# Gathering raw rows for the first edge loop before the table exists, with a gather ring of twice the depth, and `p` computed inside the edge loops

## The chip, the cores and the metric

One core of a Trainium2 chip runs the program. The time is the device time of one execution in microseconds; the median of three executions is compared. Five engines work beside each other and wait for each other by semaphores: TensorE (PE), VectorE (DVE), ScalarE (ACT), GpSimd (POOL) and SyncE (SP, which only issues DMAs here).

## The reference

A graph layer over 6250 nodes with 128 features and 106250 edges that are sorted by `dst`:

```python
h = jnp.maximum(_layernorm(x, axis=-1), 0.0)
msgs = h[edge_dst] @ Wd + h[edge_src] @ Ws + edge_weight[:, None] * ww[None, :] + bm
agg = jax.ops.segment_max(msgs, edge_dst, num_segments=n)     # 0 where a node has no edge
hidden = jax.nn.relu(h @ W1a + agg @ W1b + b1)
x = x + hidden @ W2 + b2
```

The call passes `src` and `dst` in the order `edge_src`, `edge_dst`. All edges of a segment share `h[edge_dst] @ Wd + bm`, so this part can be added after the maximum.

## The kernel before, in words

Nodes stand in 49 tiles of 128, in seven groups of seven (`TG`, `NTG`). Edges stand as 128 chunks (one a partition) of 832 columns; a loop handles 32 columns, in 8 slots of 4 (`SLOTS`, `G`), and there are 26 loops (`LOOPS`).

**Table.** For each group of node tiles DVE computes the statistics (`stats_group`, `rstd_group`), POOL normalizes six of seven tiles (L393) and ACT the seventh (L458), PE turns them (L922), ACT takes the Relu out of PSUM (L469), PE projects with `ws` (L934), ACT copies the result (L477) and SP stores it to `q_tab` in HBM (L300), and the turned `h` to `hT` (L295).

**Pieces and p.** PE projects all tiles a second time, in another layout (`t_group`, L953). ACT and DVE split the result into three bfloat16 pieces (L498, L645, L504, L652), which stay in SBUF. Between these groups PE computes `p = h @ Wd` (`p_group`, L966), and DVE adds the bias `bm` into `pm` (`take_p`, L657). Then ACT and DVE compute `rise`, `rise_hi` and `rise_lo` from `dst` (L516 to L520, L670, L727).

**Edge loops.** The source rows of seven of the eight slots come by indirect DMAs that POOL issues, one for each column of 128 edges (L405), into the ring `gath`, which holds one loop. The gather into a slot waits until DVE has read that slot in the loop before. The rows of slot 6 (`PS`) of loops 1 to 25 come from PE: ACT makes one-hot columns from `src` for each node tile (L540, a ring of 14), PE multiplies them with the three pieces (L1021, 49 tiles x 3 in a loop), ACT copies the sum to `gath` (`keep_columns`, L529), and PE turns it (`turn_columns`, L998) in the next loop at tile 3. DVE adds `edge_weight * ww` (`message`, L754) and takes the running maximum (`maximum`, L764); a factor `keep` restarts it at a new node. SP stores each slot to `m_tab` (L335).

Beside this, loops 4 to 20 of PE carry three chunk rows each (`chunk_row`, L985 to L989), by which DVE counts (`count_row`, L739) where the last edge of each node stands (`last_i`). A row waits for the count of the row before last. From loop 21 ACT multiplies `pm` with the mask `has` (L547), ten tiles a loop.

**Update.** Once all of `m_tab` is stored, POOL gathers the last running maximum of each node (L432). A carry between chunks is computed by PE and DVE (L1028, L844, L1030), and groups of four tiles go through `agg`, the hidden layer and the output (L867 to L853).

The order on each engine is the order in which the program is written: an instruction that waits holds everything behind it on its engine.

## Time and profile before

| | |
|---|---|
| median of three executions | 1034.29 us (1034.03 to 1035.38) |
| profiled execution | 1034.94 us, its span 1033.1 us |
| busy: PE, DVE, ACT, POOL | 958.8 (93%), 627.2 (61%), 864.0 (84%), 760.8 (74%) |
| mean granted clock of PE | 0.975 |
| gathers from the table (L405) | 732, busy 692.5 us, mean 946 ns |
| one-hots on ACT (L540) | 1225, busy 789.9 us, mean 718 ns |
| one-hot matmuls on PE (L1021) | 3675 |
| normalizations on POOL (L393) | 40, busy 19.0 us |

A busy share is an average over stages with different limits. PE's matmuls are pipelined and their ends are modelled, so 93% is not PE at its peak. POOL's issue gaps of 0.3 us between two gathers are not in its busy time.

### The profile page before, as it was taken

How to read it: one execution, taken by the hardware profiler on the slowest of the kernel's cores; microseconds unless marked ns; L12 is line 12 of the kernel's file. 1: busy time of each engine (PE TensorE's matmuls, PEld its weight loads, DVE VectorE, ACT ScalarE, POOL GpSimd, SP SyncE). 2: the span in 40 equal slices, each digit the busy share in tenths (PEclk: the TensorE clock that was granted, in tenths of full speed). 3: DMA queues.
4: the chain of work that ended last, by engine and by line, in shares of the span. 5: the costliest groups of instructions: out<-in, count | busy, mean ns of one | idle time of the engine just before them, and what ended most of it. 6: DMA issues, size and time to landing. Idle time of an engine off the chain costs nothing.

```text
span 1033.1 us, 17488 instructions
## 1 busy us (share of the span) xinstructions
PE 958.8 (93%) x4719; PEld 481.2 (47%) x4719; DVE 627.2 (61%) x2145; ACT 864.0 (84%) x1372; POOL 760.8 (74%) x839
## 2 busy tenths in 40 slices
PE   7759999999999999999999999999999999993687
PEld 6644444444444444444444444444444444441455
DVE  7479754666566656655665666566655554555575
ACT  4449999999999999999999998989999999991122
POOL 6577777777777777777777777777777777777674
PEclk9989999999999999999999999999999999996799
DMA  7623443433344344434443344344334433433232
GB/s 270 237 62 125 155 123 115 125 124 119 110 132 127 103 124 125 127 107 128 123 125 105 123 135 122 106 125 124 120 116 126 125 111 117 125 116 111 70 105 97
DMA packets 65921, 128.23 MB, mean 124 GB/s; under 512 B 17648, under 2 KB 18800, under 8 KB 65856
## 3 DMA queue, kind: packets, MB, share of 16 engines
q1 hardware_dynamic: 40576, 76.04, 20.3%
q0 software_dynamic: 24992, 51.23, 19.2%
q8 instruction: 36, 0.59, 0.2%
q14 instruction: 29, 0.24, 0.1%
q10 hardware_dynamic: 288, 0.13, 0.1%
HBM read 63.18 MB, written 60.95 MB: 120 GB/s over the span
## 4 chain that ended last, share of the span: by engine, by line
POOL 48%; issue 20%; DMA 12%; DVE 10%; ACT 5%; PE 2%; DVEq 2%; POOLq 0%; SPq 0%
POOL gath L405 44%; DMA gath<-q_tab,src_idx 10%; DVE ps L754 4%; ACT hots L540 4%; DVE runm L764 3%; POOL gath L432 3%; DMA gath<-m_tab,last_i 1%; PE ps L953 1%; DVEq L754 1%; DVE ps L645 1%; DVE pieces L652 0%; ACT pieces L498 0%; DMA bm_b<-in_L_gnn_bm_dram 0%; POOL gath L393 0%; PE ps L966 0%
## 5 line engine op out<-in xcount | busy, mean ns | idle before, releaser
L405 POOL DMA_INDIRECT gath<-q_tab,src_idx x732 | 692.5, 946 | 230.6 <-issue 206.4
L540 ACT ACTIVATE hots<-src_b,hot_bias 128x512 fp8e4<-128x512 int32 x1225 | 789.9, 718 | 42.6 <-PE ps L1021 42.2
L1021 PE MATMUL ps<-hots,pieces 128*128 128x512 fp8e4 x3675 | 808.6, 380 | 6.0 <-ACT hots L540 6.0
L1021 PEld LDWEIGHTS ps<-hots,pieces 128*128 128x128 bf16 x3675 | 356.5, 98 | 428.4 <-issue 9.8
L754 DVE SCALAR_TENSOR_TENSOR ps<-ps,w_sb,gath 128x128 f32<-128x128 f32 x732 | 241.9, 353 | 325.6 <-DMA gath<-q_tab,src_idx 325.3
L764 DVE SCALAR_TENSOR_TENSOR runm<-runm,keep,ps 128x128 f32<-128x128 f32 x832 | 282.7, 340 | 21.9 <-DVE runm L764 0.2
L432 POOL DMA_INDIRECT gath<-m_tab,last_i x49 | 47.2, 963 | 21.7 <-issue 12.2
L739 DVE TENSOR_SCALAR_CACHE_REDUCE below<-ps,node_k 128x832 bf16<-128x832 f32 x51 | 55.0, 1078 | 0.0
L556 ACT COPY aggT<-ps 128x512 f32<-128x512 f32 (+1 forms) x13 | 7.3, 561 | 46.4 <-PE ps L1062 46.4
L985 PE MATMUL ps<-rise_hi,reached 128*128 128x416 bf16 x102 | 34.5, 338 | 6.4 <-DVE below L739 6.4
L987 PE MATMUL ps<-rise_lo,reached 128*128 128x416 bf16 x102 | 34.5, 339 | 0.0
L754 DVE SCALAR_TENSOR_TENSOR ps<-ww_b,w_sb,ps 128x128 f32<-128x128 f32 x100 | 32.6, 348 | 2.1 <-PE ps L998 2.1
L560 ACT ACTIVATE gath<-ps,b_col 128x512 f32<-128x512 f32 (+1 forms) x13 | 8.6, 663 | 27.7 <-PE ps L1072 27.7
L867 DVE SCALAR_TENSOR_TENSOR gath<-ps,drop,gath 128x128 f32<-128x128 f32 x49 | 16.0, 346 | 22.4 <-DMA gath<-m_tab,last_i 21.0
L393 POOL TENSOR_SCALAR gath<-xs,rstd,shift 128x128 f32<-128x128 f32 x40 | 19.0, 493 | 8.7 <-DVE shift L603 8.2
L998 PE MATMUL ps<-ident,gath 128*128 128x128 f32 x100 | 15.8, 281 | 7.2 <-ACT gath L529 7.2
L498 ACT ACTIVATE pieces<-ps 128x896 bf16<-128x896 f32 x7 | 6.4, 917 | 19.2 <-PE ps L953 19.2
L529 ACT COPY gath<-ps 128x512 f32<-128x512 f32 x25 | 14.5, 582 | 8.3 <-PE ps L1021 8.3
L1062 PE MATMUL ps<-ident,gath 128*128 128x128 f32 x49 | 8.4, 295 | 12.8 <-DVE gath L876 12.8
L985 PEld LDWEIGHTS ps<-rise_hi,reached 128*128 128x128 bf16 x102 | 9.9, 97 | 21.2 <-issue 12.8
L953 PE MATMUL ps<-ws,hT 128*128 128x128 f32 x98 | 12.4, 280 | 7.1 <-DVE pieces L652 6.3
L998 PEld LDWEIGHTS ps<-ident,gath 128*128 128x128 f32 x100 | 12.3, 144 | 13.8 <-ACT gath L529 7.5
(109 smaller groups left out, 385.4 us busy)
## 6 DMA issues: line engine op xcount, KB each, us to landing
m_tab<-runm SPq DMA_DIRECT2D x208, 256.0 KB, 2.2
gath<-q_tab,src_idx POOLq DMA_INDIRECT x732, 2.6
src_b<-in_src_pe_dram SPq DMA_DIRECT2D x25, 256.0 KB, 4.1
xs<-in_x_dram SPq DMA_DIRECT2D x7, 448.0 KB, 8.9
hT<-runm SPq DMA_DIRECT2D x7, 448.0 KB, 2.8
q_tab<-gath SPq DMA_DIRECT2D x7, 448.0 KB, 2.6
out_dram<-xs SPq DMA_DIRECT2D x12, 256.0 KB, 2.1
gath<-m_tab,last_i POOLq DMA_INDIRECT x49, 2.5
```

What stands on the lines that cost most here:

```text
L393: pool.tensor_scalar(xn[:, g % 2, t % TG, :], xs[:, t, :], rstd[:, t:t + 1], shift[:, t:t + 1], ALU.mult, ALU.add).then_inc(normed, 1)
L405: pool.indirect_dma_start(gath[:, s, j, :], None, q_tab, bass.IndirectOffsetOnAxis(src_idx[:, col:col + 1], 0)).then_inc(last_gathered[j] ...
L432: pool.indirect_dma_start(gath[:, slot, j, :], None, m_tab, bass.IndirectOffsetOnAxis(last_i[:, t + 1:t + 2], 0)).then_inc(m_gathered[slot ...
L540: nc.scalar.activation(hots[:, n % RING, :], src_b[:, i % 2, :], ACT.Abs_reciprocal_sqrt, bias=hot_bias[:, t:t + 1], scale=STEEP, saturate ...
L739: nc.vector.tensor_scalar(below[:, :, :], ps_row[odd], node_k[:, bass.ds(c, 1)], None, ALU.is_le, ALU.add, accum_out=within[:, bass.ds(c, ...
L754: nc.vector.scalar_tensor_tensor(out=ps_msg[:, (s * G + j) % MSGS, :], in0=ww_b[:, :] if by_pe else ps_ww, scalar=w_sb[:, bass.ds(i * PER_ ...
L764: nc.vector.scalar_tensor_tensor(out=runm[:, s, j, :], in0=before, scalar=keep[:, bass.ds(i * PER_LOOP + s * G + j, 1)], in1=ps_msg[:, (s ...
L953: last = nc.tensor.matmul(ps_t[g % 2][:, j * D:(j + 1) * D], hT[:, (g * TG + j) * P:(g * TG + j + 1) * P], ws[:, :], start=True, stop=True)
L985: nc.tensor.matmul(ps_row[c % 2][:, h, :], reached[:, c % 3, :], rise_hi[:, h * HB:(h + 1) * HB], start=True, stop=False)
L987: nc.tensor.matmul(ps_row[c % 2][:, h, :], reached[:, c % 3, :], rise_lo[:, h * HB:(h + 1) * HB], start=False, stop=True)
L998: last = nc.tensor.transpose(ps_qe[:, j, :], gath[:, PS, j, :], ident[:, :])
L1021: last = nc.tensor.matmul(ps_acc[i % 2], pieces[:, k, t, :], hots[:, n % RING, :], start=t == 0 and k == 0, stop=t == NT - 1 and k == PIEC ...
```

## The change

- **Raw rows.** The gathers of loop 0 read `x` itself and start as soon as the indices of 32 columns are there, which a small DMA on ACT's queue brings. DVE computes the statistics of the 32 gathered columns in two halves, ACT normalizes the first 16 and DVE the other 16, PE turns each slot, ACT writes the Relu back, and PE projects with `ws` into PSUM (`turn_raw`, `raw_keep`, `raw_q`), from where DVE's `message` reads. The last two slots are projected inside PE's first edge loop.
- **Table.** The node tiles are normalized by DVE (four of seven) and ACT (three). ACT writes the Relu into `hT` directly; the seven DMAs that did this are gone. Two small operations of each statistics group are gone.
- **Ring.** `gath` is there twice; loops use the two in turn. A gather waits for the reader of the loop before last. The buffers that lay in `gath` and `runm` during the table phase now lie in `pieces`; some others share space.
- **Loops of PE.** PE makes slot 6 for loops 1 to 24 (`PE_LOOPS`). In loop 25 all eight slots are gathered.
- **p.** `p` is computed in 13 parts within PE's loops 2, 3 and 4 and taken by DVE within its loops 2, 3 and 4. `rise` and its parts move into loops 1 and 2, `b2` into loop 1.
- **Counts and masks.** The chunk rows move one loop back (5 to 21), and ACT masks all of `pm` after its last one-hot.

The diff, cut to its core:

```diff
-COUNT_FROM = 3
+COUNT_FROM = 4
 COUNT_TO = COUNT_FROM + COUNT_LOOPS
-MASKS = 10
-MASK_FROM = COUNT_TO + 1
+SEL_AT = COUNT_TO + 1
+PE_LOOPS = LOOPS - 2
+RAW_HALF = SLOTS // 2
+RAW_BANKS = (6, 3, 2, 0, 4, 5, 6, 3)
+RAW_LATE = 6
+RAW_AT = 12
+P_PARTS = -(-NT // G)
+P_AT = ((2, (20, 26, 32, 38, 44)), (3, (6, 12, 18, 24, 30, 36, 42)), (4, (6,)))
+P_AFTER = ((2, (3, 4, 5, 6, 7)), (3, (0, 1, 2, 3, 4, 5, 6)), (4, (0,)))
...
+        gath_2 = [sb(f"gath_{i}", [P, SLOTS, G, D]) for i in range(2)]
+        gath = gath_2[0]
...
+            pool.wait_ge(src_first, 16)
+            for s in range(SLOTS):
+                for j in range(G):
+                    col = s * G + j
+                    pool.indirect_dma_start(gath_2[0][:, s, j, :], None, x,
+                                            bass.IndirectOffsetOnAxis(src_idx[:, col:col + 1], 0)
+                                            ).then_inc(raw_in[s], 16)
+            pool.wait_ge(src_in, 16)
             pool.wait_ge(q_stored[0], 16 * (NTG - NTG // 2))
             pool.wait_ge(q_stored[1], 16 * (NTG // 2))
-            pool.wait_ge(src_in, 16)
-            def gather_group(i, s):
-                for j in range(G):
-                    col = i * PER_LOOP + s * G + j
-                    pool.indirect_dma_start(gath[:, s, j, :], None, q_tab,
-                                            bass.IndirectOffsetOnAxis(src_idx[:, col:col + 1], 0)
-                                            ).then_inc(last_gathered[j] if (i, s) == (LOOPS - 1, SLOTS - 1)
-                                                       else gathered[s], 16)
-            for i in range(LOOPS):
+            for i in range(1, LOOPS):
                 for s in range(SLOTS):
-                    if i and s == PS:
+                    if s == PS and i <= PE_LOOPS:
                         continue
-                    if i:
-                        pool.wait_ge(edge_step, (i - 1) * (OPS * SLOTS) + OPS * (s + 1))
-                    gather_group(i, s)
+                    if i == 2:
+                        pool.wait_ge(rq_made, s + 1)
+                    elif i > 2:
+                        pool.wait_ge(edge_step, (i - 2) * (OPS * SLOTS) + OPS * (s + 1))
+                    if s == PS:
+                        pool.wait_ge(qe_made, PE_LOOPS)
+                    for j in range(G):
+                        col = i * PER_LOOP + s * G + j
+                        pool.indirect_dma_start(gath_2[i % 2][:, s, j, :], None, q_tab,
+                                                bass.IndirectOffsetOnAxis(src_idx[:, col:col + 1], 0)
+                                                ).then_inc(last_gathered[j] if (i, s) == (LOOPS - 1, SLOTS - 1)
+                                                           else gathered[i % 2][s], 16)
...
+            act.dma_start(src_idx[:, 0:PER_LOOP], src_pj[:, 0:PER_LOOP]).then_inc(src_first, 16)
...
+                for t in range(g * TG + DVE_T, (g + 1) * TG):
+                    nc.scalar.activation(xn[:, g % 2, t % TG, :], xs[:, t, :], ACT.Identity, bias=shift[:, t:t + 1],
+                                         scale=rstd[:, t:t + 1]).then_inc(act_normed, 1)
...
+            def raw_std_half(k):
+                cols = slice(k * PER_LOOP // 2, (k + 1) * PER_LOOP // 2)
+                act.wait_ge(raw_var_made, k + 1)
+                nc.scalar.activation(raw_std[:, cols], raw_var[:, cols], ACT.Sqrt,
+                                     bias=eps_col[:, 0:1]).then_inc(raw_std_made, 1)
+            raw_std_half(0)
...
+            raw_std_half(1)
+            def raw_norm(s):
+                act.wait_ge(raw_shift_made, 1 + s // RAW_HALF)
+                for j in range(G):
+                    c = s * G + j
+                    nc.scalar.activation(gath_2[0][:, s, j, :], gath_2[0][:, s, j, :], ACT.Identity,
+                                         bias=raw_shift[:, c:c + 1], scale=raw_rstd[:, c:c + 1]
+                                         ).then_inc(raw_act_normed, 1)
+            def raw_keep(s):
+                act.wait_ge(raw_turned, s + 1)
+                nc.scalar.activation(gath_2[0][:, s, :, :].rearrange("p j f -> p (j f)"), ps_turn[s % 2],
+                                     ACT.Relu).then_inc(raw_kept, 1)
+            raw_norm(0)
+            for s in range(SLOTS):
+                if s + 1 < RAW_HALF:
+                    raw_norm(s + 1)
+                raw_keep(s)
...
+                    if t == RING and i == 2:
+                        act.wait_ge(rise_made, 1)
+                        nc.scalar.copy(rise_hi[:, :], rise[:, :]).then_inc(rise_split, 1)
+                        act.wait_ge(rise_split, 1)
+                        nc.scalar.copy(ps_copy, rise_hi[:, :].rearrange("p (h c) -> p h c", h=2)).then_inc(rise_split, 1)
...
+                if i == 1:
+                    act.wait_ge(before_in, 16)
+                    act.wait_ge(edge_step, OPS * 6)
+                    nc.scalar.copy(ps_copy, before_sb[:, :].rearrange("p (h c) -> p h c", h=2)
+                                   ).then_inc(before_copied, 1)
+            keep_columns(PE_LOOPS)
+            act.wait_ge(p_taken, P_PARTS)
+            act.wait_ge(count_step, HAS_STEP)
+            for t in range(NT):
+                nc.scalar.activation(pm[:, t, :], pm[:, t, :], ACT.Identity, scale=has[:, t:t + 1]
+                                     ).then_inc(pm_masked, 1)
...
+            def norm_tiles(g):
+                dve.wait_ge(shift_made, g + 1)
+                if g >= 2:
+                    dve.wait_ge(xT_made, g - 1)
+                for t in range(g * TG, g * TG + DVE_T):
+                    nc.vector.tensor_scalar(xn[:, g % 2, t % TG, :], xs[:, t, :], rstd[:, t:t + 1],
+                                            shift[:, t:t + 1], ALU.mult, ALU.add).then_inc(dve_normed, 1)
+            stats_group(0)
+            for g in range(NTG):
                 if g + 1 < NTG:
-                    stats_group(g + 1, x_in[g + 1])
+                    stats_group(g + 1)
                 rstd_group(g)
-            dve.wait_ge(xT_made, NTG - 2)
-            dve.wait_ge(shift_made, NTG)
-            for t in range(NT - TG + POOL_LAST, NT):
-                nc.vector.tensor_scalar(xn[:, (NTG - 1) % 2, t % TG, :], xs[:, t, :], rstd[:, t:t + 1],
-                                        shift[:, t:t + 1], ALU.mult, ALU.add).then_inc(dve_normed, 1)
+                norm_tiles(g)
...
+            def raw_stats_half(k):
+                cols = slice(k * PER_LOOP // 2, (k + 1) * PER_LOOP // 2)
+                done = k * (PER_LOOP // 2 + SMALL)
+                for s in range(k * RAW_HALF, (k + 1) * RAW_HALF):
+                    dve.wait_ge(raw_in[s], 16 * G)
+                    for j in range(G):
+                        nc.vector.bn_stats(raw_stats[:, s * G + j, :], gath_2[0][:, s, j, :]).then_inc(raw_step, 1)
...
+            raw_stats_half(1)
+            raw_rstd_half(1)
+            for c in range(PER_LOOP // 2, PER_LOOP):
+                if c == PER_LOOP // 2:
+                    dve.wait_ge(raw_shift_made, 2)
+                tile = gath_2[0][:, c // G, c % G, :]
+                nc.vector.tensor_scalar(tile, tile, raw_rstd[:, c:c + 1], raw_shift[:, c:c + 1], ALU.mult,
+                                        ALU.add).then_inc(raw_dve_normed, 1)
+            dve.wait_ge(in_psum, 1)
...
+            def take_p(k):
+                n = min(G, NT - k * G)
+                if k == 0:
+                    dve.wait_ge(weights_in, 16 * WEIGHTS)
+                dve.wait_ge(p_made, k + 1)
+                nc.vector.tensor_tensor(pm[:, k * G:k * G + n, :], ps_p[k % 3][:, 0:n, :],
+                                        bm_b[:, :].rearrange("p (t f) -> p t f", t=1).broadcast_to([P, n, D]),
+                                        ALU.add).then_inc(p_taken, 1)
+            def spread_b2():
+                dve.wait_ge(b2_in, 16)
+                dve.wait_ge(act_normed, NTG * (TG - DVE_T))
+                nc.vector.tensor_copy(ps_b2, b2_b[:, :]).then_inc(in_psum, 1)
+                dve.wait_ge(in_psum, 2)
...
+                            in1=ps_raw[s][:, j, :] if n == 0 else ps_qe[:, j, :] if by_pe else gath_2[odd][:, s, j, :],
...
+                    if n == 1 and s == PS - 1:
+                        high_rise()
+                    if n == 2 and s == 1:
                         low_rise()
-            edge_loop(0, first=True)
+                    for k, (at, slots) in enumerate(P_AFTER):
+                        if n == at and s in slots:
+                            take_p(sum(len(x) for _, x in P_AFTER[:k]) + slots.index(s))
...
+            def turn_raw(s):
+                if s < RAW_HALF:
+                    pe.wait_ge(raw_act_normed, G * (s + 1))
                 else:
+                    pe.wait_ge(raw_dve_normed, G * (s - RAW_HALF + 1))
+                if s == 0:
                     pe.wait_ge(q_taken, NTG)
+                if s >= 2:
+                    pe.wait_ge(raw_kept, s - 1)
+                for j in range(G):
+                    last = nc.tensor.transpose(ps_turn[s % 2][:, j * P:(j + 1) * P], gath_2[0][:, s, j, :], ident[:, :])
+                last.then_inc(raw_turned, 1)
+            def raw_q(s):
+                pe.wait_ge(raw_kept, s + 1)
+                if s >= RAW_LATE:
+                    pe.wait_ge(edge_step, OPS * (s - RAW_LATE + 1))
+                if s == 4:
+                    pe.wait_ge(raw_kept, SLOTS)
+                for j in range(G):
+                    last = nc.tensor.matmul(ps_raw[s][:, j, :], gath_2[0][:, s, j, :], ws[:, :], start=True, stop=True)
+                last.then_inc(rq_made, 1)
+            def p_part(k):
+                if k == 0:
                     pe.wait_ge(weights_in, 16 * WEIGHTS)
-                for j in range(TG):
-                    last = nc.tensor.matmul(ps_p[:, j * D:(j + 1) * D], hT[:, (g * TG + j) * P:(g * TG + j + 1) * P],
-                                            wd[:, :], start=True, stop=True)
+                    pe.wait_ge(rise_step, 3)
+                if k >= 3:
+                    pe.wait_ge(p_taken, k - 2)
+                for j in range(min(G, NT - k * G)):
+                    t = k * G + j
+                    last = nc.tensor.matmul(ps_p[k % 3][:, j, :], hT[:, t * P:(t + 1) * P], wd[:, :],
+                                            start=True, stop=True)
                 last.then_inc(p_made, 1)
 
-            t_group(0)
-            t_group(1)
             for g in range(NTG):
-                p_group(g)
-                if g + 2 < NTG:
-                    t_group(g + 2)
+                t_group(g)
+            pe.wait_ge(t_made, NTG)
+            turn_raw(0)
+            turn_raw(1)
+            for s in range(2, SLOTS):
+                raw_q(s - 2) if s - 2 < 4 else None
+                turn_raw(s)
+            raw_q(4)
+            raw_q(5)
...
+            for i in range(1, PE_LOOPS + 1):
                 for t in range(NT):
                     n = (i - 1) * NT + t
                     if t == TURN_AT and i > 1:
-                        if i == 2:
-                            pe.wait_ge(rise_step, 3)
                         turn_columns(i - 1)
+                    if t == 0 and i == 2:
+                        pe.wait_ge(edge_step, OPS * SLOTS)
+                    if i == 1 and t == RAW_AT:
+                        for s in range(RAW_LATE, SLOTS):
+                            raw_q(s)
+                    for k, (at, steps) in enumerate(P_AT):
+                        if i == at and t in steps:
+                            p_part(sum(len(x) for _, x in P_AT[:k]) + steps.index(t))
```

## Rows read from the trace of the kernel before

**Rows 1.** Page, part 4: engines in the chain that ended last
```profile
POOL 48%; issue 20%; DMA 12%; DVE 10%; ACT 5%; PE 2%; DVEq 2%; POOLq 0%; SPq 0%
```

**Rows 2.** Waits of the whole span: us in total, times, longest
```profile
DVE ps L754 <- DMA gath<-q_tab,src_idx: 325.3, 146, 5.0
...
PE ps L985 <- DVE below L739: 6.4, 13, 1.2
```

**Rows 3.** Line 405, the gathers from the table: ns min/median/max, first and last start
```profile
L405 POOL DMA_INDIRECT gath<-q_tab,src_idx x732: 941/947/1126, 38.3 to 952.8; - x183
...
DMA to landing us min/median/max: 2.4/2.6/5.0
```

**Rows 4.** Timeline of ACT, its column copies (L529): start us, us, instruction, [idle]
```profile
113.30 0.56 ACT L529 COPY gath<-ps 128x512 f32<-128x512 f32 x1
...
146.09 0.59 ACT L529 COPY gath<-ps 128x512 f32<-128x512 f32 x1
...
178.26 0.59 ACT L529 COPY gath<-ps 128x512 f32<-128x512 f32 x1
...
212.61 0.59 ACT L529 COPY gath<-ps 128x512 f32<-128x512 f32 x1
...
770.75 0.59 ACT L529 COPY gath<-ps 128x512 f32<-128x512 f32 x1
...
794.47 3.01 ACT L547 ACTIVATE pm<-pm,has 128x128 f32<-128x128 f32 x10
...
937.04 0.59 ACT L529 COPY gath<-ps 128x512 f32<-128x512 f32 x1 [8.34 <-PE ps L1021]
```

**Rows 5.** Timeline, preparation, the start of the one-hots, and after the edges
```profile
37.08 0.92 ACT L498 ACTIVATE pieces<-ps 128x896 bf16<-128x896 f32 x1 [1.71 <-PE ps L953]
...
57.19 1.83 PE L953 MATMUL ps<-ws,hT 128*128 128x128 f32 x14 [1.57 <-DVE pieces L652]
...
62.15 1.83 PE L953 MATMUL ps<-ws,hT 128*128 128x128 f32 x14 [1.57 <-DVE pieces L652]
...
67.97 1.08 DVE L652 TENSOR_TENSOR pieces<-ps,pieces 128x896 bf16<-128x896 f32 x1
...
76.19 35.60 PE L1021 MATMUL ps<-hots,pieces 128*128 128x512 fp8e4 x156 [6.04 <-ACT hots L540]
114.01 1.09 PE L998 MATMUL ps<-ident,gath 128*128 128x128 f32 x4 [2.21 <-ACT gath L529]
...
959.81 3.78 PE L1040 MATMUL ps<-cprev,onehot 128*128 128x128 f32 x16 [0.48 <-DVE cprev L848]
```

**Rows 6.** PE by stretch: us, busy (instructions), granted clock, DMA share, GB/s
```profile
36.00:42.00 6.00, 3.82 (x35) 1.00 0.77 259
57.00:62.00 5.00, 3.39 (x28) 1.00 0.19 52
76.00:78.00 2.00, 1.81 (x5) 0.50 0.41 128
114.00:120.00 6.00, 5.99 (x23) 0.72 0.44 140
```

**Rows 7.** Timeline of DVE: two slots of the first loops, and the last slot
```profile
102.94 0.61 DVE L754 SCALAR_TENSOR_TENSOR ps<-ps,w_sb,gath 128x128 f32<-128x128 f32 x2
...
105.14 0.61 DVE L754 SCALAR_TENSOR_TENSOR ps<-ps,w_sb,gath 128x128 f32<-128x128 f32 x2
...
955.04 0.35 DVE L754 SCALAR_TENSOR_TENSOR ps<-ps,w_sb,gath 128x128 f32<-128x128 f32 x1
...
957.79 0.47 PE L1028 MATMUL ps<-ident,runm 128*128 128x128 f32 x1 [19.45 <-DVE runm L764]
```

**Rows 8.** Three lines of DVE: ns min/median/max, first and last start
```profile
L577 DVE BATCH_NORM_STATS2 stats<-xs x49: 269/275/295, 4.5 to 23.0; 128x6 f32<-128x128 f32 x49
...
L623 DVE TENSOR_SCALAR gath<-xs,rstd,shift x3: 384/519/520, 25.8 to 26.5; 128x128 f32<-128x128 f32 x3
...
L838 DVE TENSOR_SCALAR onehot<-tile_step,key_t x49: 259/277/361, 958.7 to 1019.8; 128x128 f32<-128x128 f32 x49
```

More of the change, by code:

```diff
@@ L62 @@
 NTG = NT // TG
[L63 to L65 removed]
+DVE_T = 4
 UG = 4
@@ L138, in build @@
         rstd = sb("rstd", [P, NT])
+        raw = aggT[:, :, :].rearrange("p s f -> p (s f)")
+        raw_stats = raw[:, 0:6 * PER_LOOP].rearrange("p (c k) -> p c k", k=6)
+        raw_sums = raw[:, 6 * PER_LOOP:8 * PER_LOOP].rearrange("p (c k) -> p c k", k=2)
+        raw_diff, raw_var, raw_std, raw_rstd, raw_shift = [raw[:, k * PER_LOOP:(k + 1) * PER_LOOP] for k in range(8, 13)]
         shift = sb("shift", [P, NT])
@@ L221, in build @@
         std_made = sem("std_made")
-        normed = sem("normed")
+        src_first = sem("src_first")
+        raw_in = [sem(f"raw_in{i}") for i in range(SLOTS)]
+        raw_step = sem("raw_step")
+        raw_var_made = sem("raw_var_made")
+        raw_std_made = sem("raw_std_made")
+        raw_scaled = sem("raw_scaled")
+        raw_shift_made = sem("raw_shift_made")
+        raw_act_normed = sem("raw_act_normed")
+        raw_dve_normed = sem("raw_dve_normed")
+        raw_turned = sem("raw_turned")
+        raw_kept = sem("raw_kept")
+        rq_made = sem("rq_made")
         act_normed = sem("act_normed")
@@ L226, in build @@
         h_made = sem("h_made")
-        h_kept = [sem(f"h_kept{i}") for i in range(HS)]
         q_made = sem("q_made")
@@ L231, in build @@
         edge_step = sem("edge_step")
-        gathered = [sem(f"gathered{i}") for i in range(SLOTS)]
+        gathered = [[sem(f"gathered{b}_{i}") for i in range(SLOTS)] for b in range(2)]
         last_gathered = [sem(f"last_gathered{j}") for j in range(G)]
@@ L267, in build @@
         out_rows = out.rearrange("(p t) f -> p t f", p=P)
-        def groups_in(slot):
-            return len(range(slot, NTG, HS))
         CONSTS = 10
@@ L766, in maximum @@
                             in1=ps_msg[:, (s * G + j) % MSGS, :], op0=ALU.min, op1=ALU.max).then_inc(edge_step, 1)
-                    if not first:
+                    if n != 0:
                         if s == 0:
@@ L933, in q_group @@
                 for j in range(TG):
-                    last = nc.tensor.matmul(ps_q[slot][:, j * D:(j + 1) * D], hring[:, g % HS, j * P:(j + 1) * P],
+                    last = nc.tensor.matmul(ps_q[slot][:, j * D:(j + 1) * D], hT[:, (g * TG + j) * P:(g * TG + j + 1) * P],
                                             ws[:, :], start=True, stop=True)
@@ L945, in t_group @@
             def t_group(g):
-                for k in range(HS):
-                    if g == 0:
-                        pe.wait_ge(h_kept[k], 16 * groups_in(k))
                 if g >= 2:
@@ L980, in chunk_row @@
                     pe.wait_ge(b2_added, NTG)
+                    pe.wait_ge(p_taken, P_PARTS)
                 if c >= 2:
@@ L997, in turn_columns @@
                 for j in range(G):
-                    last = nc.tensor.transpose(ps_qe[:, j, :], gath[:, PS, j, :], ident[:, :])
+                    last = nc.tensor.transpose(ps_qe[:, j, :], gath_2[1][:, PS, j, :], ident[:, :])
                 last.then_inc(qe_made, 1)
-            pe.wait_ge(p_taken, NTG)
-            pe.wait_ge(t_made, NTG)
-            for i in range(1, LOOPS):
+            for i in range(1, PE_LOOPS + 1):
                 for t in range(NT):
```

254 lines of the change are left out of this document (106 added, 148 removed).

## The prediction

> **What bounds the kernel now.** I read the chain of waits first: it is POOL's gathers with their issue gaps, 48% and 20% of the span [rows 1]. The waits say the same from the other side: DVE waited 325 us for gathers from the table [rows 2]. The 732 gathers start between 38.3 and 952.8 us [rows 3], which is 1.251 us each, so a loop of 28 takes 35.0 us and nothing ever interrupts POOL. After the last gather DVE needs until 957.8 [rows 7], and 75.3 us of update phase follow.
>
> Then I looked for what is late next. One of eight slots comes from PE, by one-hot matmuls. PE works from 76.2 [rows 5] until ACT copies the last columns at 937.0 [rows 4]. DVE takes these columns from the slot before last, so about 15 us after they are there. PE is the runner-up by 15 us only, and this margin decides what the change is worth. Its loops, from one ACT copy to the next: 32.8 and 32.2 us for the second and third, 34.35 for the fourth, the first with three chunk rows, 34.85 on average for the 17 with chunk rows, 33.3 for the last five [rows 4]. The 0.5 us above 34.35 is PE waiting for DVE's row counts, which hang on gathers [rows 2]. The last five are slowed by ACT, which puts ten `pm` masks of 0.30 us into a loop [rows 4].
>
> **What the change does to POOL.** It loses the 40 normalizations and its wait for the table, and begins with 32 gathers of raw rows. The indices for them come by a small DMA at the head of ACT's queue; I estimate a start at 5 us (the first load of x had landed by 4.5 [rows 8]). They end at 5 + 32 x 1.251 = 45. The table is stored by then. 24 loops of 28 and 4 more follow, 704 gathers: 45 + 704 x 1.251 = 926. The deeper ring lets them run on while DVE waits for PE, with a few us of stalls in loops 4 and 5, where the slot that is to be overwritten is read late. POOL is then done 22 to 27 us earlier than before. If POOL stayed the bound, that would be the gain.
>
> **What it does to PE.** It has 24 loops of one-hots, not 25, but it starts them later and carries more in them. Let T be the start of the first one-hot matmul (76.2 before).
> First the loops, by their own rows. From T to the first copy it was 37.1 us; now 0.9 more, since ACT converts `before_sb` there (a copy of that size took under 0.9), and the two raw projections on PE hide in that. Second loop: 32.8 + 5 parts of `p`. Third and fourth: 32.2 each + 7 and 1 parts. A table tile costs 1.83/7, about 0.25 us [rows 5], so all 49 tiles of `p` cost 12.1 us, and all of it lies on PE's path. 17 loops with chunk rows at 34.35, since the row counts no longer hang on gathers that are late (DVE reaches slot 2 of a loop some 17 us after PE began it, PE asks for it at 27): 584.0. Three plain loops with the masks gone, 97.5 with the small sel matmuls. Sum: 38.0 + 32.8 + 2 x 32.2 + 12.1 + 584.0 + 97.5 = 828.8. Before it was 937.0 - 76.2 = 860.8. So PE saves 32 us after T. I take the waits that the change adds in these loops (for `p_taken`, for `rise_step`, ACT's wait for `rise_made` with all later one-hots queued behind it) at zero: DVE follows PE by 5 to 20 us in each case, and DVE has 12 us of idle time in each loop. If the cover is gone they cost 2 to 4 us once.
>
> Now T. Three terms.
> (1) The table. The 28 + 21 normalizations move from POOL to DVE (four per group) and ACT (three). DVE's last one was done at 27.0 [rows 8]. It gets 25 more; the price of one is bounded by 0.42 (the three beside a busy POOL) and about 0.22 (the one-hot comparisons of the same shape; both [rows 8], less the overlap of neighbours). I take 0.30: +7.5, less 14 small operations of about 0.1, +6.1. Then `keep` as before and 16 raw statistics at 0.21, with four small ones and a square root, 4.1 us. ACT stands in `raw_std_half(0)` for that, and the first `high_piece` is queued behind it: 39.6 where it was 37.1 [rows 5]. +2.5, with +0.5 and +5.5 as bounds.
> (2) The pieces. A group costs 4.96 us (57.19 to 62.15 [rows 5]) by a ring through PE, ACT and DVE in which the `p` groups are not a link, so taking them out gives no more than 1.6 us: the last `low_piece` ends at 69.05 + 2.5 - 1.6 = 70.0. But `p` filled PE's gaps. It was busy 3.4 of 5 us at full clock [rows 6]; now it works 1.7 and idles 3.1. After 6 us of idle time it had the half clock; after 2.2 us it had it once (at 114) and once not (36 to 42) [rows 5, 6]. At the half clock a group takes 3.3 us, 14 passes of 0.236 (16 in 3.78 [rows 5]), and the ring grows by 1.6. Five groups: between 0 and 7.9. The gaps are nearer to the rows with a fall, I take 6: 76.0.
> (3) The raw rows. DVE does 16 more statistics (3.8 with the small ones), then the square root, then ACT and PE hand each other slot after slot: a normalization of four (1.2 to 1.6), a turn (1.09 at the half clock [rows 5], 0.65 at the full), a Relu copy 0.6, a projection (1.9 or 1.0). Followed link by link, PE's eighth turn ends 22.7 us after the last `low_piece` at the half clock and about 18 at the full one; with the copy, the table load (1.28) and the first one-hot it is 25.4 or 20.6. Before this stretch was 7.1. I take 22.
> T = 76 + 22 = 98, with 89 and 106 as the ends.
>
> **The end.** The last copy is at 98 + 828.8 = 926.8. Copy and turn take 1.4. Then DVE, which until now ended on the last gather, has slots 6 and 7 of loop 24 and all eight of the last loop to do: 9 x 2.19 (102.94 to 105.14) + 2.70 for the last [rows 7] + 0.5 for `drop` and the mask = 22.9. This stretch is new on the path. 951.1, against 957.8: 6.7 us sooner. ACT masks `pm` in one piece, 49 x 0.30 = 14.7 us, beside these slots, and is ready before them; if it weren't, the update would wait. The update phase is unchanged. The profiled execution took 1034.94 (span 1033.1), so 1028.2; it lies 0.65 above the median of the three, so I say 1027.6. The gain is gone above T = 104.7.
>
> **Rivals.**
> (a) POOL stays the bound. It needs T under 84. End of edges 930 to 937, time 1007 to 1014. For it: the chain of now is POOL's. Against: T would have to stay within 8 us of today's with all of the raw work added. Chance 0.04.
> (b) Slower: the half clock reaches back into the table phase. There PE needs 7 turns and 7 projections a group, 7 x 0.27 + 3.3 = 5.2 us at the half clock against DVE's 3.7. The table ends 10 us later, the pieces take their full 7.9 and the raw rows their 25.4: T = 113, time about 1043. It decides from T = 105 on. For it: PE now waits for DVE and ACT in each group. Against: a group has 2.6 to 3 us of PE work in 3.7. With what reaches only part of that way, chance 0.15.
> (c) DVE's new normalizations and POOL's gathers do hold each other up: 28 x 0.7 us in the table phase, T about 115, 1045. Against it: the one-hot comparisons (TENSOR_SCALAR, float32, SBUF to SBUF) ran beside POOL's gathers 49 times and took 277 ns at the median and 361 at most [rows 8], so none was held for a gather of 0.95 us. 0.02.
> The Trainium skill, SBUF — State Buffer, section "Who interferes with whom", says that such an operation in its two-port mode and GpSimd exclude each other for a whole instruction, which is what (c) would be. The trace shows no wait of that length.
> (d) The added work and the later start just cancel the lost loop, T between 102.5 and 106.5: within 0.2%, 1032 to 1036, chance 0.10.
> (e) The forecast, T between 89 and 102: 1018 to 1032, 0.69.
> 0.2% (2 us) is what a measurement of this kernel can tell from no change. Faster 0.73 (a, e), same 0.10, slower 0.17 (b, c). The range 1015 to 1039 leaves out most of (a) and the far part of (b) and (c).
>
> **What would show it.** T is the first row of the one-hot matmuls: 98. Raw gathers end at 45, the last table gather at 926 to 932, and POOL is idle before the end of the edges by some 20 us. DVE's wait for gathers falls from 325 us to little, and its wait for PE's turned columns comes in its place. The chain of waits names PE and ACT, not POOL. The clock in the stretch of the pieces is below 1.00. Loops with chunk rows take 34.35. I am wrong if the chain still runs over POOL, if T is off by more than 9 us, or if PE waits for DVE inside the loops by more than 4 us in all.

## The result, and the profile after

The changed kernel takes 1018.97 us (median of 4 runs, 1018.07 to 1019.79), the kernel before in the same session 1034.19 (4 runs, 1034.03 to 1035.38). The ratio is 0.9851, 95% interval 0.9838 to 0.9863: 15.2 us faster, where I forecast 6.7. The time lies in the range that I had given, but the gain is more than twice the forecast one. The profiled execution took 1019.45, with a span of 1017.6.

First the chain of waits from the page of the profile, which answers to [rows 1]. PE has taken POOL's place:

```profile
PE 81%; DVE 9%; POOL 3%; ACT 2%; issue 2%; DMA 2%; DVEq 0%; POOLq 0%; SPq 0%
```

The waits of the whole span (us in total, times, longest) answer to [rows 2]. DVE's 325 us for gathers are gone. It now waits once in a loop for PE's turned columns, and the last of these waits is the one on the path:

```profile
DVE ps L824 <- PE ps L1105: 262.8, 24, 14.5
...
PE ps L1029 <- DVE pieces L711: 15.7, 5, 3.1
...
PE ps L1105 <- ACT gath L546: 3.7, 2, 3.0
```

The gathers from the table, with DMA landing, answer to [rows 3]. They start 7.4 us later than before, are 28 fewer, and the last one starts 24.2 us earlier:

```profile
L416 POOL DMA_INDIRECT gath<-q_tab,src_idx x704: 942/947/1005, 45.7 to 928.6; - x176
its engine sat idle before it (us, times) until:
  issue: 186.9, 613
  DVE runm L834: 14.9, 49
  DVE ps L824: 13.3, 40
  PE ps L1056: 3.0, 2
...
DMA to landing us min/median/max: 2.4/2.5/4.4
```

ACT's timeline (start, us, instruction) with the first `high_piece` and the column copies answers to [rows 4, 5]. PE's loops are the distances between copies:

```profile
35.14 0.92 ACT L503 ACTIVATE pieces<-ps 128x896 bf16<-128x896 f32 x1
...
130.34 0.56 ACT L546 COPY gath<-ps 128x512 f32<-128x512 f32 x1
...
166.28 0.59 ACT L546 COPY gath<-ps 128x512 f32<-128x512 f32 x1
...
204.68 0.59 ACT L546 COPY gath<-ps 128x512 f32<-128x512 f32 x1
...
237.06 0.59 ACT L546 COPY gath<-ps 128x512 f32<-128x512 f32 x1
...
821.01 0.59 ACT L546 COPY gath<-ps 128x512 f32<-128x512 f32 x1
...
917.79 0.59 ACT L546 COPY gath<-ps 128x512 f32<-128x512 f32 x1 [8.34 <-PE ps L1133]
```

PE's timeline from the pieces to the end of the edges. The table's second product (L1029) now takes 3.36 us a group instead of 1.83 [rows 5], the raw rows stand between 78.51 and 92.34, T is the first row of L1133, and the last row is the end of the edges (957.79 before [rows 7]):

```profile
39.80 2.90 PE L1029 MATMUL ps<-ws,hT 128*128 128x128 f32 x14 [3.13 <-DVE pieces L711]
45.83 3.36 PE L1029 MATMUL ps<-ws,hT 128*128 128x128 f32 x14 [3.13 <-DVE pieces L711]
...
78.51 1.09 PE L1045 MATMUL ps<-ident,gath 128*128 128x128 f32 x4 [9.87 <-issue]
...
90.40 2.02 PE L1056 MATMUL ps<-ws,gath 128*128 128x128 f32 x16 [0.78 <-ACT gath L532]
92.34 7.94 PE L1133 MATMUL ps<-hots,pieces 128*128 128x512 fp8e4 x36
...
941.98 0.47 PE L1140 MATMUL ps<-ident,runm 128*128 128x128 f32 x1 [22.90 <-DVE runm L834]
```

And the granted clock (the number behind the POOL column) in the pieces and the raw rows, to be held against [rows 6]. From 44 us on it is 0.50, the lower of its two levels (1.2 GHz), with PE idle for 12.6 of 26 us:

```profile
37.00:44.00 7.00, 2.90 (x14) 2.60 (x14) 2.92 (x6) 2.69 (x4) 5.48 (x6) 0.74 0.76 223
44.00:70.00 26.00, 13.43 (x56) 12.25 (x56) 8.41 (x9) 6.91 (x9) 19.60 (x22) 0.50 0.23 61
72.00:80.00 8.00, 1.09 (x4) 0.71 (x4) 7.49 (x33) 3.43 (x10) 6.17 (x7) 0.50 0.19 55
80.00:84.00 4.00, 4.00 (x19) 4.00 (x20) 2.67 (x11) 4.00 (x11) 1.35 (x2) 0.50 0.08 24
84.00:88.00 4.00, 4.00 (x35) 4.00 (x35) 3.93 (x16) 1.66 (x3) 2.88 (x4) 0.91 0.37 115
```

### The profile page after: what moved, and what is told of

Same layout as the page of the kernel before. It is cut to its first block, busy times and chain, and to the rows that moved or that the text cites. A ratio compares the mean times of both kernels' runs of the same rounds, so it can differ in the third digit from the quotient of the medians.

```text
span 1017.6 us, 17092 instructions
## 1 busy us (share of the span) xinstructions
PE 938.3 (92%) x4664; PEld 485.1 (48%) x4664; DVE 636.5 (63%) x2222; ACT 854.7 (84%) x1363; POOL 746.5 (73%) x803
## 4 chain that ended last, share of the span: by engine, by line
PE 81%; DVE 9%; POOL 3%; ACT 2%; issue 2%; DMA 2%; DVEq 0%; POOLq 0%; SPq 0%
PE ps L1133 71%; POOL gath L434 3%; DVE ps L824 2%; PE ps L1029 2%; PE ps L1094 2%; PE ps L1092 2%; DVE runm L834 2%; ACT hots L563 1%; PE ps L1068 1%; PE ps L1105 1%; DMA gath<-m_tab,last_i 1%; DVE stats L609 1%; PE ps L1056 1%; DVE pieces L711 1%; DVE pieces L639 1%
## 5 line engine op out<-in xcount | busy, mean ns | idle before, releaser
L416 POOL DMA_INDIRECT gath<-q_tab,src_idx x704 | 666.0, 946 | 218.2 <-issue 186.9
L563 ACT ACTIVATE hots<-src_b,hot_bias 128x512 fp8e4<-128x512 int32 x1176 | 764.2, 720 | 42.1 <-PE ps L1133 41.9
L1133 PE MATMUL ps<-hots,pieces 128*128 128x512 fp8e4 x3528 | 776.0, 379 | 0.0
L1133 PEld LDWEIGHTS ps<-hots,pieces 128*128 128x128 bf16 x3528 | 341.5, 98 | 399.5 <-ACT hots L563 0.9
L824 DVE SCALAR_TENSOR_TENSOR ps<-ps,w_sb,gath 128x128 f32<-128x128 f32 x704 | 233.8, 354 | 28.9 <-issue 24.4
L824 DVE SCALAR_TENSOR_TENSOR ps<-ww_b,w_sb,ps 128x128 f32<-128x128 f32 x128 | 42.0, 351 | 269.1 <-PE ps L1105 262.8
L808 DVE TENSOR_SCALAR_CACHE_REDUCE aggT<-ps,node_k 128x832 bf16<-128x832 f32 x51 | 55.0, 1079 | 0.0
L393 POOL DMA_INDIRECT gath<-in_x_dram,src_idx x32 | 31.1, 973 | 11.4 <-issue 9.2
L1029 PE MATMUL ps<-ws,hT 128*128 128x128 f32 x98 | 19.6, 382 | 15.7 <-DVE pieces L711 15.7
L1029 PEld LDWEIGHTS ps<-ws,hT 128*128 128x128 f32 x98 | 18.1, 284 | 17.0 <-DVE pieces L711 17.0
L1174 PE MATMUL ps<-ident,gath 128*128 128x128 f32 x49 | 8.5, 297 | 14.4 <-DVE gath L957 14.3
```

Of the source, the lines that this page charges most:

```text
L393: pool.indirect_dma_start(gath_2[0][:, s, j, :], None, x, bass.IndirectOffsetOnAxis(src_idx[:, col:col + 1], 0)).then_inc(raw_in[s], 16)
L416: pool.indirect_dma_start(gath_2[i % 2][:, s, j, :], None, q_tab, bass.IndirectOffsetOnAxis(src_idx[:, col:col + 1], 0)).then_inc(last_gat ...
L563: nc.scalar.activation(hots[:, n % RING, :], src_b[:, i % 2, :], ACT.Abs_reciprocal_sqrt, bias=hot_bias[:, t:t + 1], scale=STEEP, saturate ...
L808: nc.vector.tensor_scalar(below[:, :, :], ps_row[odd], node_k[:, bass.ds(c, 1)], None, ALU.is_le, ALU.add, accum_out=within[:, bass.ds(c, ...
L824: nc.vector.scalar_tensor_tensor(out=ps_msg[:, (s * G + j) % MSGS, :], in0=ww_b[:, :] if sums_in_psum else ps_ww, scalar=w_sb[:, bass.ds(i ...
L1029: last = nc.tensor.matmul(ps_t[g % 2][:, j * D:(j + 1) * D], hT[:, (g * TG + j) * P:(g * TG + j + 1) * P], ws[:, :], start=True, stop=True)
```

## The experiments

All ratios are to the kernel before, run beside them on the same chip (medians 1034.3 to 1035.7). The runs were made in three groups, each on its own chip, and the control stands in the first (with the next three experiments); times across groups are compared by these ratios. "Edges end" is the start of PE's first matmul behind the edge loops, as in the last row of the timeline above.

**The changed kernel again.**

> The changed kernel again, as the control of this group: 1019 us, last column copy at 918, end of the edges at 942.

Measured: 1019.28 (1017.67 to 1019.31), ratio 0.9854 [0.9838, 0.9871]. In its profiled execution T is 90.6 and the edges end at 940.23, each 1.7 us before those of the profile above. That is the spread between two executions of one kernel, and here it is the clock in the pieces: PE's second group took 1.83 us in the control (2.90 above), the fourth 2.51 (3.36), and the granted clock was 0.58 in 48:70. Differences of 1 us in T between two single traces say nothing for that reason.

**The clock in the pieces.** 20 transposes of the identity behind each `t_group` but the first, into a bank that nobody reads:

```
 for g in range(NTG):
     t_group(g)
+    if g:
+        ...
+        for _ in range(20):
+            nc.tensor.transpose(ps[:, 5, 0:P], ident[:, :], ident[:, :])
```

> 20 idle turns of the identity on PE behind each group of the pieces from the second on, nothing else. Theory A (the half clock in the pieces is what `p` had kept away, and the start of the one-hots passes on one to one): the ring goes from 6.49 us a group back to 4.96, the last low_piece from 72.8 to about 66, the first one-hot matmul from 92.3 to 84, the time 8 us below the control, and POOL comes close to being last. Rival (the ring is set by the hand-overs between ACT and DVE, the clock only goes along): the clock rises, the ring stays at 6.5, the time is within 2 us of the control, or some us slower where the idle turns are in the way.

Measured: 1012.52 (1012.41 to 1012.99), ratio 0.9790 [0.9773, 0.9806], 6.8 us under the control. PE by stretch shows the clock kept:

```profile
37.00:44.00 7.00, 5.88 (x52) 5.41 (x49) 3.99 (x7) 3.15 (x4) 5.47 (x6) 1.00 0.79 227
44.00:65.00 21.00, 16.05 (x136) 15.09 (x136) 9.52 (x10) 7.76 (x9) 15.82 (x18) 1.00 0.25 64
```

The ring is back at 4.96 us a group (6.49 without them), the last `low_piece` ends at 65.6 instead of 72.8, and the edges end at 935.37. So idle work makes the kernel faster. Apart from one wait that keeps the idle transposes off a bank in use, nothing else changed.

**`p` back between the pieces.** In this run the loads of `wd` and `bm` stand ahead of the table's stores, `p` comes in groups of seven tiles, and nothing of it stands in the loops:

```
-for g in range(NTG):
-    t_group(g)
+t_group(0)
+t_group(1)
+for g in range(NTG):
+    p_group(g)
+    if g + 2 < NTG:
+        t_group(g + 2)
...
-if i == at and t in steps:
-    p_part(...)
```

> `p` goes back between the groups of the pieces as before the change, all else as in the changed kernel. Theory A (`p` was free there and kept PE at full clock; in the loops it costs 11 us on PE's path): the one-hots start at about 86, the last column copy comes at 901 and not at 918, and PE is no longer last: POOL's last table gather at 925, edges end at 930, the time 12 us below the control. Rival B (PE has nothing to give away in the preparation, `p` costs its 12 us there too): start of the one-hots at 100 or later, the time within 3 us of the control. Rival C (POOL still has room): the whole 17 us come off.

Measured: 1005.09 (1004.46 to 1005.74), ratio 0.9715 [0.9699, 0.9731], 14.2 us under the control: the fastest of all. From PE's timeline: the product of the table at 1.83 us again, T at 88.41, the end of the edges at 928.44. The last copy is at 904.25.

```profile
39.88 1.83 PE L1027 MATMUL ps<-ws,hT 128*128 128x128 f32 x14 [1.57 <-DVE pieces L711]
...
88.41 1.90 PE L1131 MATMUL ps<-hots,pieces 128*128 128x512 fp8e4 x8
...
928.44 0.47 PE L1138 MATMUL ps<-ident,runm 128*128 128x128 f32 x1 [22.90 <-DVE runm L835]
```

So moving `p` into the loops was the part of the change that cost: between the pieces it stands in PE's gaps and the clock stays up, and in the loops each of its matmuls delays the end. It isn't free between the pieces either. T is 88.41 here and was 84.44 with idle transposes in its place: the last group of `p` and DVE's addition behind it hold the second half of the raw statistics, which start at 69.16 us and not at 65.55. PE's loops are 9.6 us shorter for it (815.84 us from T to the last copy, 825.45 in the changed kernel).

**The ring of one loop.** POOL waits for the reader of the loop before, as in the kernel before:

```
-if i == 2:
-    pool.wait_ge(rq_made, s + 1)
-elif i > 2:
-    pool.wait_ge(edge_step, (i - 2) * (OPS * SLOTS) + OPS * (s + 1))
+if i >= 2:
+    pool.wait_ge(edge_step, (i - 1) * (OPS * SLOTS) + OPS * (s + 1))
```

> POOL's gather into a slot waits for the reader of the loop before, as with a ring of one loop; the memory stays as it is. Theory A (PE is the bound, POOL has 13 us to spare, and follows PE when it is held): POOL stalls for some 20 us in the first loops, the last gather at about 938, the end of the edges 0 to 3 us later than the control's 942, the time 0 to +3. Rival (the deeper ring is what gave the gain): 10 us or more slower than the control.

Measured: 1036.25 (1034.31 to 1038.2), ratio 1.0015 [1.0005, 1.0024], 17 us over the control. My expectation was wrong. The gathers from the table and what POOL sat idle for, and the gather behind the long stall:

```profile
L413 POOL DMA_INDIRECT gath<-q_tab,src_idx x704: 940/944/990, 45.6 to 955.1; - x176
its engine sat idle before it (us, times) until:
  issue: 189.3, 621
  DVE runm L831: 45.3, 45
```

```profile
108.05 0.94 POOL L413 DMA_INDIRECT gath<-q_tab,src_idx  x1 [27.77 <-DVE runm L831]
```

PE isn't touched (last copy 917.35), but the last gather starts 28.3 us later than in the control (926.8), and the edges end at 958.80. POOL needs 28 x 1.25 = 35.0 us for a loop and PE 34.35, so what POOL loses while the first loop is still waiting for PE it never gets back. With the deeper ring POOL goes on while that loop waits; its longest wait in the loops of the profile after is 2.65 us, at 83.10. I had taken its lead of 13 us over PE's end as slack; it is the ring that makes it. Without the deeper ring the whole change is worth nothing.

**A quarter of `p` in the loops.** 36 of its 49 matmuls left out (`for j in range(1)` in `p_part`), so `p` of these tiles is missing:

> The changed kernel with only the first tile of each p part projected (13 of the 49 matmuls on wd; p of the other 36 tiles is left out, and the waits, the 13 additions and everything else stay). It prices p inside the loops. Theory L (a matmul that stands in a loop is on the path that sets the end, since TensorE never waits there: in the trace after, the 28 tiles of the second to fourth loop stretch them by 6.2 us over the plain 32.2, 0.22 us a tile): T unchanged within 0.5, the stretches from copy 1 to copy 4 together 7 to 9 us shorter (36 x 0.22 = 7.9), edges end 932 to 934, median 1010 to 1012.5. POOL's last gather, 926.8 to 928.6 in the trace after, doesn't move, so POOL plus one slot's edges (some 5 us) ends at 932 to 933.6: TensorE and POOL arrive together. Rival P (POOL already sets the end, TensorE only seems to): no gain at all beyond 1 us, 1018 to 1019.5, with POOL and not PE named ahead of the last messages. Rival H (p's matmuls hide behind VectorE's or ScalarE's work in the loops): stretches unchanged, 1018 to 1019.5, PE idle growing by 8 us.

Measured: 1010.85 (1010.18 to 1011.49), ratio 0.9772 [0.9755, 0.9788]. The first four column copies:

```profile
130.43 0.56 ACT L546 COPY gath<-ps 128x512 f32<-128x512 f32 x1
163.02 0.59 ACT L546 COPY gath<-ps 128x512 f32<-128x512 f32 x1
196.73 0.59 ACT L546 COPY gath<-ps 128x512 f32<-128x512 f32 x1
229.11 0.59 ACT L546 COPY gath<-ps 128x512 f32<-128x512 f32 x1
```

The second stretch went from 35.94 to 32.59 with 15 tiles fewer, the third from 38.40 to 33.71 with 21 fewer: 0.223 us a tile in both. T was 92.43, so it didn't move. The edges end at 934.03, 7.95 earlier than in the profile after. A product in these loops costs its full time, and nothing hides it.

**POOL's elementwise work beside the table.** 40 normalizations of `x` on POOL ahead of the raw gathers, read by nobody:

```
+for t in range(40):
+    pool.wait_ge(x_in[t // TG], 16)
+    pool.tensor_scalar(cprev[:, :], xs[:, t, :], 1.0, 0.0, ALU.mult, ALU.add)...
```

> The changed kernel with 40 added tensor_scalars on POOL over 128x128 tiles of x (their result is used by nobody) ahead of its raw gathers, so that POOL works beside the table's norms as it did before the change; the raw gathers start later by these 40. It tells why the table came 4.5 us earlier than I forecast. Theory D (POOL's elementwise work beside VectorE slows VectorE's small operations, which were 0.09 to 0.10 us apart after and up to 0.36 before): VectorE's group pace goes from 3.43 back to 3.8 to 4.3 us while POOL's operations run, the first high_piece from 35.1 to 37 to 40. Rival X (only the wait for x, or work moved off the engine, made the difference): pace stays 3.4 to 3.5 and the first high_piece is within 0.5 of 35.1. The end is worse in both, since the raw gathers and so all of POOL's stream start later by POOL's 40 operations, and POOL's last gather had 8 us to spare: if they take 20 us, the end is 8 to 14 us later; I read this run for the table alone.

Measured: 1031.93 (1031.29 to 1032.45), ratio 0.9974 [0.9963, 0.9984]. POOL's 40 operations ran from 4.41 to 19.83, and DVE's timeline shows what they did to it (the last two rows stand after their end):

```profile
10.35 1.44 DVE L614 BATCH_NORM_STATS2 stats<-xs 128x6 f32<-128x128 f32 x7
...
14.14 1.44 DVE L614 BATCH_NORM_STATS2 stats<-xs 128x6 f32<-128x128 f32 x7
...
16.59 1.42 DVE L644 TENSOR_SCALAR pieces<-xs,rstd,shift 128x128 f32<-128x128 f32 x4
17.92 1.44 DVE L614 BATCH_NORM_STATS2 stats<-xs 128x6 f32<-128x128 f32 x7
...
23.83 1.12 DVE L644 TENSOR_SCALAR pieces<-xs,rstd,shift 128x128 f32<-128x128 f32 x4
24.86 1.45 DVE L614 BATCH_NORM_STATS2 stats<-xs 128x6 f32<-128x128 f32 x7
```

A group took 3.79 us with POOL beside it and 3.44 without, four normalizations 1.42 and 1.12, and the statistics 1.44 in both. So POOL's elementwise work does slow DVE, but little, at the lower edge of what I expected (3.8 to 4.3): 0.35 us a group, nearly all of it in the normalizations (the six small operations took 0.98 us against 0.92). The mark I had named for it failed: the first `high_piece` came at 47.27, not at 37 to 40, because ACT stands in the square root of the raw statistics ahead of it and the raw rows were 15 us late. The time is 12.7 us longer, as I had expected, but not for the reason that I had given. POOL was not last (its last gather starts at 941.3, and the edges end at 954.75). The late `high_piece` moved T to 103.82, and DVE's last wait in the loops is for PE's columns:

```profile
931.96 0.61 DVE L830 SCALAR_TENSOR_TENSOR ps<-ww_b,w_sb,ps 128x128 f32<-128x128 f32 x2 [13.37 <-PE ps L1111]
```

**Who bounds the best version.** Three runs on the kernel with `p` between the pieces. First idle transposes in the stretch of the raw rows:

```
+for _ in range(50):    # ahead of the first raw turn
+    nc.tensor.transpose(ps[:, 1, 0:P], ident[:, :], ident[:, :])
...
+    for _ in range(4):     # behind each raw turn but the last
```

> The kernel with p's groups back between the pieces, and in it idle transposes of the identity on TensorE ahead of the raw turns (50) and behind each raw turn but the last (4 each), so that the granted clock doesn't fall while TensorE waits for the first normalized raw rows (it was 0.56, 0.50 and 0.80 in 66:72, 72:78 and 78:84 us of that kernel). Both theories expect the raw stretch (first raw turn to the table load) to shrink from 11.2 us by 1 to 3 and T from 88.4 to 85.5 to 87.5, and TensorE's last copy from 904.3 to 901.5 to 903.5. Theory PB (POOL is the bound of that kernel: it issues from the end of the raw gathers without a stop, last gather at 923.4, and one slot's edges behind it end at 928.4): edges end 928 to 929 all the same, median 1004.5 to 1005.5, the wait ahead of the last messages goes to POOL's gathers. Rival TE (TensorE still sets the end): edges end 925.5 to 927.5, median 1002 to 1004.

Measured: 1006.64 (1006.32 to 1007.11), ratio 0.9731 [0.9714, 0.9747]. Then only the 50 ahead:

> The kernel with p's groups back between the pieces and only the 50 idle transposes ahead of the first raw turn; none stand between the raw turns, where in the run before they took as much of TensorE's time (28 of them, 3.1 us) as the full clock gave back. Both theories expect the raw stretch to lose 2 us or so of its half-clock turns and T to go from 88.4 to 86 to 87.5, and the last copy of a loop from 904.3 to 902 to 903.5. Theory PB (POOL's stream of gathers is the bound once TensorE is early): edges end 928 to 929, median 1004.5 to 1005.5. Rival TE (TensorE sets the end): edges end 926 to 927.5, median 1002.5 to 1004.

Measured: 1007.2 (1006.06 to 1008.6), ratio 0.9729 [0.9712, 0.9745]. Both ran at clock 1.00 in 72:84 (0.50 and 0.80 without), and neither moved the start of the loops forward: T was 88.47 and 88.95 against 88.41, the last copy 905.6 and 904.4 against 904.25. I had expected T 1 to 2 us earlier. So these two don't tell the theories apart. They say something else: in that stretch PE's speed is hardly what decides. From ACT's first raw normalization to T it took 14.8 us in the second run and 15.2 without the idle transposes. Its last two slots of projections wait for the Relu copies (`PE ps L1059`, 0.78 us behind ACT in both), so what I see there is the exchange with ACT.

The third takes PE's work away instead, 8 of 147 one-hot products in each loop (their part of the gathered rows is missing):

```
 for k in range(PIECES):
+    if k == 1 and 40 <= t < 48:
+        continue
```

> The kernel with p's groups back between the pieces, with 8 of the 147 one-hot matmuls of each of the 24 loops left out (the second piece of tiles 40 to 47, so the gathered rows of those nodes miss a part). It takes about 8 x 24 x 0.22 = 42 us of TensorE's work off its path, far more than any clock can give. Theory PB (POOL, 704 gathers of the table at 1.247 us from 45.7 on, is the bound as soon as TensorE is 0.1 us early): last copy of a loop at 862 to 872, POOL's last gather at 923 to 924 as before, edges end 928 to 929, median 1004 to 1006, the last messages waiting for POOL's gathers and no longer for TensorE. Rival TE (TensorE sets the end, POOL only follows it through the buffers it must wait for): POOL's last gather comes earlier with it, edges end 890 to 915, median 967 to 991.

Measured: 1007.12 (1006.36 to 1007.63), ratio 0.9723 [0.9707, 0.9739], nothing gained. The last copy is 36 us earlier, at 868.4, and the last gather comes no earlier (925.6, against 923.4). The column copies and the gathers, then the waits of DVE in 700:932 us:

```profile
L546 ACT COPY gath<-ps x24: 561/564/586, 125.7 to 868.4; 128x512 f32<-128x512 f32 x24
...
L416 POOL DMA_INDIRECT gath<-q_tab,src_idx x704: 941/947/1047, 46.0 to 925.6; - x176
```

```profile
DVE ps L825 <- DMA gath<-q_tab,src_idx: 95.1, 44, 3.8
...
DVE ps L825 <- PE ps L1106: 2.7, 2, 2.3
```

POOL sets the end here: the edges end at 929.62, 4.0 us behind its last gather. In the kernel with `p` between the pieces PE and POOL arrive together within 1 us. There the edges end 5.0 us behind the last gather, and by the trace PE is still the last of the two (DVE's one wait from 880 us on is for its columns):

```profile
DVE ps L825 <- PE ps L1106: 13.4, 1, 13.4
```

PE has nothing more to give than this 1 us. I conclude that a kernel faster than 1005 would have to take gathers from POOL or let it begin earlier; no run tried that.

## Why the prediction was right in kind and wrong in size

Right was the mechanism: the chain passed from POOL to PE; raw gathers end at 45 (last at 44.5 and 1.0 long), table gathers in 926 to 932 (928.6); the clock fell in the pieces; the 17 loops with chunk rows took 583.95 us against 584.0; first stretch 38.0 against 38.0; the three added waits cost nothing (PE's one wait in the loops is 3.0 us for ACT's first column copy); from the last copy to the end of the edges 24.2 against 24.3. POOL is idle for 12 us before that end, not for some 20, because the end came earlier.

The edges ended at 941.98, not at 951.1. The 9.1 us are 5.7 of T (92.34, not 98) and 3.4 of the loops (825.4, not 828.8). T's 5.7 are 4.4 too much in term (1) and 2.5 in term (3), less 1.2 too little in term (2).

- **Term (1), the table: the step that failed.** I took its first `high_piece` to 39.6; it came at 35.14, 2 us before the old one. From DVE's last normalization on, the 6.5 us of my sum are exact (28.67 to 35.14); the whole 4.4 us miss lies before it. I had added the moved work to a finish of 27.0 as if the old phase had held nothing that would go with it. DVE's timelines, before and after, show what it held:

```profile
8.14 1.45 DVE L577 BATCH_NORM_STATS2 stats<-xs 128x6 f32<-128x128 f32 x7 [1.49 <-DMA xs<-in_x_dram]
...
25.11 0.20 DVE L601 RECIPROCAL rstd<-std 128x7 f32<-128x7 f32 x1 [0.46 <-ACT std L448]
```

```profile
27.51 1.16 DVE L639 TENSOR_SCALAR pieces<-xs,rstd,shift 128x128 f32<-128x128 f32 x4
```

  DVE had waited 1.49 us for the second part of `x` and 0.46 for the last square root, and doesn't any more. Its eight small operations had taken 1.28 us a group beside POOL's normalizations, and 0.89 in the one group ahead of POOL's first; the six that remain take 0.92. Over all groups that is 2.3 us, where I had taken off 1.4. So they were slow beside POOL; that there are two fewer gained nothing. The three normalizations that DVE already had took 1.16 us and would take 0.77 now. And a normalization costs 0.26 us, not 0.30: 1.1 us for 25. Together 4.4. The experiment with POOL's work beside the table shows that such work does slow DVE; in it the small operations lost only 0.06 us a group, so the 0.39 of before is read from one trace and not reproduced. Why the wait for `x` went was not tried.
- **Term (2), the pieces.** Right in kind, 1.2 too small: the half clock came in the second group and held to the last, +7.2 us, not 6. Its price of 1.6 a group was right (1.53).
- **Term (3), the raw rows.** 19.5 us, not 22. From the last `low_piece` to T it was 18.8 with the pieces at full clock. My sum by links gave 25.4 at the half clock and 20.6 at the full one, so it was too long at either. The clock was back by 84 us, and the runs with idle transposes showed that this stretch follows PE's clock by 0.4 us at most.
- **`p`.** 0.223 us a tile, not 0.25: I had divided the busy time of seven tiles by seven (1.83/7 is 0.26), and that time holds the last matmul in full (0.275 us in the trace), though the next instruction starts before it ends. That is 1.3 of the 3.4 us.
- **The second loop** is another 1.3: without `p` it takes 31.5 us, not 32.8. It is the clock. The 32.8 was read from a loop in which the granted clock had fallen to 0.72 in 114:120 [rows 6]. In the profile after it didn't fall there, nor in the control; with idle transposes in the pieces and with `p` between them it fell again, and the loop took 32.79 us in both (`p` taken off in the first). With the idle transposes around the raw turns the clock stood at 0.50 from 127 to 133 us, and the loop took 34.09. The same stretch after the first column copy, after and with `p` back:

```profile
130.00:136.00 6.00, 5.04 (x26) 2.56 (x27) 4.25 (x14) 5.97 (x10) 4.48 (x6) 1.00 0.29 91
```

```profile
126.00:132.00 6.00, 4.97 (x17) 2.18 (x18) 4.17 (x13) 5.97 (x10) 4.47 (x6) 0.72 0.33 97
```

  PE had stood idle for 2.98 us before it in both, so the length of this wait alone doesn't say whether the clock falls. That this loop kept its clock was luck for the gain. The last three loops are 0.7 us shorter than I took.
- **Rival (b)**, the half clock in the table phase, didn't come (1.00 in the phase). **Rival (a)**, POOL as the bound, I had placed below T = 84. With T at 84.44 (idle transposes) PE was still last, which fits. The two met at T = 88 only with `p` out of the loops. **Rival (c)**: four normalizations beside the gathers took 1.12 us, and the longest single one of 28 took 0.53, so none was held for the 0.95 us of a gather. I had cited the rule of the Trainium skill (SBUF — State Buffer, "Who interferes with whom") by which DVE in its two-port mode and GpSimd exclude each other for a whole instruction. The trace shows no such exclusion between these two; it doesn't show whether the normalizations ran in that mode.
- **The deeper ring** I had counted with "a few us of stalls". It is worth 17 us, more than the 15 of the whole change (1036.25 without it, 1019.28 with it). I had priced what it lets POOL do, and never what POOL would do without it.

Put together: POOL's last gather starts 24.2 us earlier, but the edges end 15.8 us earlier, since PE is last now. On PE the half clock of the pieces costs 7 us and `p` in the loops up to 11. The two don't add up: `p` between the pieces takes away both, costs 4 us at T, and gains 14.2.

## What to carry to other kernels

When work moves from one engine to another, look for what the old placement cost its neighbours (a wait, slower small operations) before adding the moved work to the old finish. Work that stands in an engine's gaps can be cheap there and keep TensorE's clock up; here it still cost 4 us at T, because DVE had to take its results. The same work in a loop where the engine never waits costs its full time (11 us). Where two engines take nearly the same time for a loop (35.0 and 34.35 us here), a stall at the start is kept to the end, and the depth of the ring between them decides.

## What the runs showed of the hardware

- PE's granted clock was 0.50 from 44 to 70 us while it stood idle 3.13 us before each group of 3.36 us. With 20 idle transposes a group the gaps were 0.95 us and the clock 1.00, and the kernel took 6.8 us less.
- After one wait of 2.98 us in the second loop the granted clock stayed at 1.00 (the profile after) or fell to 0.72 over 6 us (with `p` between the pieces); the fall cost 1.3 us.
- The 128x128 normalizations of DVE ran at 1.12 us for four beside POOL's indirect gathers and at 1.42 beside POOL's elementwise operations on the same tile shape; the batch statistics took 1.44 us for seven beside either.
- Indirect gathers of 128 rows left POOL every 1.25 us in every run where they didn't wait for a buffer, 0.95 of it busy.
